# Thirty of thirty-two head-pair transposes moved from TensorE to the DMA transpose

## The diff under test

Of the 32 units' results, 30 are transposed by one DMA each from `aoi` into `ao`, issued on SyncE's queue behind the unit's division; units 28 and 31 stay on TensorE. The slots of these 30 in `psP`, their four TensorE transposes and their VectorE copies are gone. SyncE's instructions are put in the order of the steps. In the first pair the rotations of groups 4 and 5 come behind the first division, in its steps 4 and 5, and not ahead of the loop. The table of fillers gives the first step of each second unit 6 or 5 matmuls where it had 4 or 3, and takes them from the steps behind it.

```diff
-        MATMULS.append([4, 2, 2] + [4, 2, 2, 2, 2, 2, 2] + [4, 2, 2, 2, 3, 3, 2, 3, 3, 3, 3]
+        MATMULS.append([4, 2, 2] + [6, 1, 1, 2, 2, 2, 2] + [4, 2, 2, 2, 3, 3, 2, 3, 3, 3, 3]
                        + [4, 2, 2, 2, 2, 3, 3, 2, 3, 3, 3, 3, 3, 3, 4])
-        AFTER.append({0: [("ao", 4 * _p - 1, 0)], 1: [("ao", 4 * _p, 0)], 3: [("ao", 4 * _p + 1, 0)],
-                      7: [("ao", 4 * _p + 2, 0)]})
+        AFTER.append({})
     elif _p < NP - 1:
-        MATMULS.append([4, 2, 2] + [3, 1, 1, 1, 1, 1, 0] + [4, 1, 1, 2, 0, 2, 2, 2, 2, 2, 2]
+        MATMULS.append([4, 2, 2] + [5, 0, 1, 0, 1, 0, 1] + [4, 1, 1, 2, 0, 2, 2, 2, 2, 2, 2]
-        AFTER.append({0: [("ao", 4 * _p - 1, 0)], 1: [("ao", 4 * _p, 0)], 2: [("ao", 4 * _p + 1, 0)],
-                      5: [("ao", 4 * _p + 2, 0)]})
+        AFTER.append({})
     else:
-        AFTER.append({0: [("ao", 27, 0)], 1: [("ao", 28, 0)], 7: [("ao", 29, 0)], 16: [("ao", 30, 0)]})
+        AFTER.append({1: [("ao", 28, 0)]})
+DIVIDE_AT = {U_LAST[u] + (1 if ic == 0 else 0): u for u, (p, ic) in enumerate(UNITS)}
+BY_PE = (28, 31)
 ...
+                            if a == 0:
+                                t.wait_ge(s_pev, SLOT["ao", 28, 0] + 1)
+                                t.wait_ge(s_ao[0], 16 * 14)
+                                t.wait_ge(s_ao[1], 16 * 14)
+                            else:
+                                t.wait_ge(s_ao[a // 4 % 2], 16 * 15)
 ...
-            for g in range(3, 6):
-                rotate(0, g)
+            rotate(0, 3)
 ...
-                if u >= 2:
-                    v.wait_ge(s_pmm, SLOT[("ao", u - 2, 0)] + 1)
+                if u - 2 in BY_PE:
+                    v.wait_ge(s_pmm, SLOT["ao", u - 2, 0] + 1)
+                elif u >= 2:
+                    v.wait_ge(s_ao[u % 2], 16 * (u // 2))
 ...
+                if n in (4, 5):
+                    rotate(0, n)
 ...
-            for e in range(4, 64):
-                swap(e)
+            def unit_move(u):
+                p, ic = UNITS[u]
+                sy.wait_ge(s_on, u + 1)
+                sy.dma_start_transpose(
+                    ao[:, 2048 * p + 512 * ic:2048 * p + 512 * ic + 512].rearrange("p (a b) -> p a b", a=4),
+                    aoi[u % 2][:, :]).then_inc(s_ao[u % 2], 16)
+            swap(4)
+            swap(5)
+            for n, (p, ic, k) in enumerate(STEPS):
+                for kind, a, g in finished(p, n - SP * p):
+                    if kind == "qk":
+                        swap(8 * a + g)
+                if n in DIVIDE_AT and DIVIDE_AT[n] not in BY_PE:
+                    unit_move(DIVIDE_AT[n])
 ...
```

More of the change, by code:

```diff
@@ L70 @@
                        + [6, 6, 7, 6, 5, 5, 6, 5, 5, 6, 5, 5, 6, 5, 5])
-        AFTER.append({0: [("ao", 27, 0)], 1: [("ao", 28, 0)], 7: [("ao", 29, 0)], 16: [("ao", 30, 0)]})
+        AFTER.append({1: [("ao", 28, 0)]})
     assert sum(MATMULS[_p]) == 8 * len(FILLERS[_p]) and len(MATMULS[_p]) == SP
-del AFTER[0][0]
 def pieces(p, s):
@@ L242, in _build_nc @@
         s_t2 = [sem("s_t20"), sem("s_t21")]
+        s_ao = [sem("s_ao0"), sem("s_ao1")]
         s_swp = [sem(f"s_swp{k}") for k in range(5)]
@@ L398, in filler @@
                         if half == 0 and a % 4 == 0 and m0 == 0:
-                            t.wait_ge(s_pev, SLOT["ao", 28 + a // 4, 0] + 1)
+                            if a == 0:
[4 more added lines that the diff above has]
+                                t.wait_ge(s_ao[a // 4 % 2], 16 * 15)
                             t.wait_ge(s_wo, 8 * 16)
@@ L910, in sync, with reload @@
                     swap((j - 11) // 2 + 1)
-            for e in range(4, 64):
-                swap(e)
-                if e == 10:
+            def reload(a):
+                sy.dma_start(ax[a][:, :], x_t[128 * a:128 * (a + 1), :]).then_inc(s_ax[a], 16)
+            def unit_move(u):
[12 more added lines that the diff above has]
+                    unit_move(DIVIDE_AT[n])
+                if n == 15:
                     sy.dma_start(bob[:, :], bass.AP(bo_t, 0, [[0, 128], [1, 1024]])).then_inc(s_bo, 16)
-                if e == 18:
+                if n == SP:
                     sy.dma_start(murb[:, :], mur_t[:, :]).then_inc(s_mu, 16)
                     sy.dma_start(mukb[:, :], muk_t[:, :]).then_inc(s_mu, 16)
[L919 to L927, removed]
+                if n == SP * (NP - 1) + 5:
+                    sy.wait_ge(s_pmm, SLOT["qk", 7, 7] + 1)
+                    for a in range(7, 11):
+                        reload(a)
+                if n == SP * (NP - 1) + 12:
+                    sy.wait_ge(s_rope, 64)
+                    for a in range(11, 15):
+                        reload(a)
             def second_move(a):
```

## What the kernel has to compute

```python
x = x + attn(layernorm(x))          # x: (8, 2048, 1024) float32
x = x + ffn(layernorm(x))

def attn(x):                        # 16 heads of 64
    q, k, v = heads(x @ Wq), heads(x @ Wk), heads(x @ Wv)
    q, k = rope(q), rope(k)
    sim = where(causal, q @ k.T * 64 ** -0.5, -inf)
    return merge(softmax(sim) @ v) @ Wo + bo

def ffn(x):
    x_prev = shift_by_one_row(x)
    xr, xk = mu_r * x + (1 - mu_r) * x_prev, mu_k * x + (1 - mu_k) * x_prev
    return sigmoid(xr @ W_r) * (square(relu(xk @ W_k)) @ W_v)
```

## Baseline

| | |
|---|---|
| time, median of 3 runs | 643.95 us |
| the profiled execution's own time | 643.65 us |
| its span on the slowest core | 642.1 us |
| TensorE matmuls busy | 594.4 us (93%) |
| ScalarE busy | 407.2 us (63%) |
| VectorE busy | 344.3 us (54%) |
| GpSimd busy | 146.0 us (23%) |
| chain that ended last | TensorE 79%, VectorE 7%, DMA 5%, issue 5%, ScalarE 2% |

### One profiled run, no edit

How to read it: one execution, slowest core, us unless ns; L and a number is a source line. 1 busy time by engine, 2 the same in 40 slices (tenths; PEclk the granted TensorE clock), 3 DMA queues, 4 the chain that set the end, 5 groups by cost and what they waited for, 6 DMA issues and landing times.

```text
span 642.1 us, 14663 instructions; the slowest of 8 cores (639.2 to 642.1 us)
## 1 busy us (share of the span) xinstructions
PE 594.4 (93%) x4773; PEld 273.1 (43%) x4864; DVE 344.3 (54%) x675; ACT 407.2 (63%) x486; POOL 146.0 (23%) x227
## 2 busy tenths in 40 slices
PE   0799799999999999899999999999999999999996
PEld 0344344444444444344444444444444444444442
DVE  2566443553544644535555454856994934755206
ACT  2697567777777677698787985466335637452260
POOL 3000521121111211211412112335420610704300
PEclk9999989999999999999999999999999999999999
DMA  8963832131031030232332323891597410601203
GB/s 179 218 205 124 114 51 58 27 55 28 20 59 27 22 56 26 38 56 48 59 62 50 55 49 81 173 199 34 90 158 114 123 76 1 198 2 42 90 1 131
DMA packets 45241, 51.34 MB, mean 80 GB/s; under 512 B 23152, under 2 KB 33392, under 8 KB 45168
## 3 DMA queue, kind: packets, MB, share of 16 engines
q1 hardware_dynamic: 35520, 34.63, 18.7%
q0 software_dynamic: 9216, 14.68, 16.4%
q10 hardware_dynamic: 432, 1.08, 0.5%
HBM read 44.08 MB, written 8.39 MB: 82 GB/s over the span
## 4 chain that ended last, share of the span: by engine, by line
PE 79%; DVE 7%; DMA 5%; issue 5%; ACT 2%; DVEq 0%; SPq 0%; ACTq 0%
PE psP L292 14%; PE psO L353 13%; PE psS L346 12%; PE psS L451 6%; PE psS L467 6%; PE psP L316 5%; DMA ax<-x 4%; PE psO L459 4%; PE psS L459 4%; PE psP L300 4%; PE psO L467 2%; PE psO L451 2%; PE psS L300 2%; PE psS L316 2%; ACT er L553 1%
## 5 line engine op out<-in xcount | busy, mean ns | idle before, releaser
L553 ACT ACTIVATE er<-psS 128x1024 bf16<-128x1024 f32 (+1 forms) x288 | 276.1, 977 | 99.5 <-PE psS L346 73.4
L859 POOL TENSOR_SCALAR_AFFINE_SELECT em<-er 128x256 bf16<-128x256 bf16 x128 | 56.1, 455 | 270.6 <-ACT er L553 237.8
L353 PE MATMUL psO<-vsb,er 128*128 128x65 bf16 x1920 | 107.5, 194 | 6.2 <-DVE aoi L679 5.8
L346 PE MATMUL psS<-qt,kt 64*128 64x512 bf16 (+3 forms) x640 | 109.6, 355 | 2.2 <-ACT er L553 0.9
L353 PEld LDWEIGHTS psO<-vsb,er 128*128 128x128 bf16 x1920 | 77.7, 97 | 54.0 <-issue 50.4
L621 DVE CAST qraw<-psP 128x512 bf16<-128x512 f32 x64 | 44.1, 690 | 94.2 <-PE psP L292 94.2
L292 PE MATMUL psP<-h1t,wq 128*128 128x512 bf16 x229 | 68.9, 383 | 6.5 <-DVE ao L687 3.0
L346 PEld LDWEIGHTS psS<-qt,kt 64*128 64x128 bf16 x640 | 28.6, 93 | 94.2 <-issue 88.9
L292 PE MATMUL psP<-h1t,wk 128*128 128x512 bf16 x235 | 66.0, 379 | 1.9 <-DVE vsb L699 1.0
L886 POOL TENSOR_TENSOR ax<-ax,vtmp 128x512 f32<-128x512 f32 x24 | 40.2, 1707 | 82.2 <-DVE vtmp L814 82.2
L573 ACT ACTIVATE rsb<-psS 128x512 bf16<-128x512 f32 x24 | 14.3, 596 | 58.9 <-PE psS L451 55.9
(11 more groups left out here) (83 smaller groups left out, 695.6 us busy)
## 6 DMA issues: line engine op xcount, KB each, us to landing
ax<-x SPq DMA_DIRECT2D x16, 512.0 KB, 7.7
swp<-qraw SPq DMA_DIRECT2D x256, 32.0 KB, 1.9
out<-ax SPq DMA_DIRECT2D x16, 512.0 KB, 2.9
xri<-x SPq DMA_DIRECT2D x9, 512.0 KB, 4.4
wvsb<-wv POOLq DMA_DIRECT2D x16, 128.0 KB, 7.7
wk<-wk POOLq DMA_DIRECT2D x8, 256.0 KB, 4.2
wq<-wq POOLq DMA_DIRECT2D x8, 256.0 KB, 4.4
wosb<-wo POOLq DMA_DIRECT2D x8, 256.0 KB, 4.0
```

Of the source, the lines that this page charges most:

```text
L346: ins = t.matmul(psS[n % 2][:, 512 * h + c0:512 * h + c0 + 512 - r0], kt[p % 2][64 * h:64 * h + 64, 128 * J:128 * J + 128], qt[p % 2][64 * ...
L353: return t.matmul(psO[:, 512 * h + 65 * b:512 * h + 65 * b + 65], weights, vsb[:, 1040 * J + 130 * p + 64 * h:1040 * J + 130 * p + 64 * h ...
L553: a.activation(er[n % 4][:, :].rearrange("p (a b) -> p a b", a=2)[:, :, 0:w], psS[n % 2][:, :].rearrange("p (a b) -> p a b", a=2)[:, :, 0: ...
L859: g.affine_select(em[d][:, :].rearrange("p (a b) -> p a b", a=2), er[n % 4][:, :].rearrange("p (a b) -> p a b", a=2)[:, :, c0:c0 + 128], [ ...
```

## On the chip

The kernel now needs 2.5% less time.

The changed kernel takes 627.66 us (median of 4 runs) against 643.95 us: the ratio is 0.9748 with a 95% interval of 0.9716 to 0.9780, 16.2 us less.

The account below looks back on a forecast made before the run. The prediction took TensorE, 93% busy, to bound attention. Savings of 8 us (transposes), 3.5 us (copy waits) and about 3.5 us (division waits) made 15 us, less 2 us: 13 us, 643.95 to 631 us, range 625 to 640.

Parts of the forecast that it names:

- Thirty groups of transposes at 0.32 us: TensorE's stream in attention: thirty groups of four transposes cost 9.6 us, counted as 8 us.
- 3.5 us of waits for their copies: Filler banks waiting for the copy into the transposed tile: 4.3 us, counted as 3.5 us because two TensorE units remain.
- The rows that gave 4.3 us: Profile rows of TensorE's waits for the copy into the transposed tile: 3.0 + 0.8 + 0.5 = 4.3 us.
- A few transposes stand where ScalarE has the longer step: Attention's transposes: because of these few, 8 us of the 9.6 us were counted.
- Moving two rotations and filling the second units' first steps save 3.5 us together: Waits for the division, 5.8 us in eight places, 3.2 us in one: both changes should save about 3.5 us.
- The two more matmuls in the second units' first step: Second units' first steps: with the two moved rotations, they save about 3.5 us of waits for the division.
- The transposing DMAs are off the path: SyncE's queue: landing after 3.1 us in the median, buffer wanted at least ten steps later, so should be off the path.
- the strongest way to a slower time: DMAs delay swaps or land late; TensorE waits about 1 us in each of 30 units: about 660 us; slower 0.05.
- Two us taken off for other limits: Whole sum: 2 us off the 15 us for steps that then meet ScalarE or the division's own latency.
- the value given: The predicted time of the changed kernel: 631 us.

## Review

### Why the prediction was right, and which of its terms were not

The main cause of the measured 16.2 us is that TensorE, which sets the pace of attention, lost 30 groups of four transposes with the filler banks that they occupied: with these moved to the DMA and nothing else changed, the kernel took 632.12 us where the kernel before took 642.53 beside it (by ratio, 10.0 us less), and its three stretches of attention behind the second division, 367.3 us before, were 11.9 us shorter on every core. The 1.9 us between the two figures are within the spread of that kernel's times (630.72 to 636.45 us); in its profiled execution one core lost 3.6 us in the second layer. The VectorE copies went with the transposes, and no run separates the two. The second cause is the moving of two rotations: alone it took the kernel from 642.53 to 638.41 us, by ratio 4.4 us less. The new table of fillers added nothing: with the old one put back into the changed kernel it took 626.58 us, against 627.66 with the new, and the ratios to the kernel before, 0.9749 and 0.9748, do not differ.

1. *Thirty groups of transposes at 0.32 us, of which 8 us count, and 3.5 us of waits for their copies: 11.5 us.* The sum was right (11.9 us), but in part by luck, because the waits for the copies were hardly there. The rows that gave 4.3 us are those of the slowest core, whose trace, like that of one other core, has 4773 matmuls to 4864 weight loads; the other six have 4864 of both. Behind these waits the first matmuls have no record, so that a wait looks longer and seems to end with the copy. The same place on the slowest core and on core 1, before:

```profile
142.52 0.38 PE L292 MATMUL psP<-h1t,wq 128*128 128x512 bf16 x1 [0.69 <-DVE ao L687]
```

```profile
140.75 0.59 PE L292 MATMUL psP<-h1t,wq 128*128 128x512 bf16 x2 [0.47 <-DVE qraw L621]
```

On the six complete cores the copies are waited for in one place in all of attention, 0.4 us, and the emptying of a filler bank (`qraw`) in eleven, 4.4 us. This second wait is one that the slots of transposes made: the banks alternate between two, so that behind such a slot the next filler needs the bank that the last filler has just left. With the DMAs alone it is gone, so that about as much was saved as foreseen, for another reason.

In units 1 to 15, with the DMAs alone, 14 groups at 0.32 us are 4.5 us, and TensorE's waits fell by 1.9 us. The waits before on core 1, then those with the DMAs alone:

```profile
PE psP L292 <- DVE qraw L621: 3.0, 7, 0.6
PE psO L353 <- DVE aoi L679: 0.9, 3, 0.3
```

```profile
PE psO L354 <- DVE aoi L687: 2.0, 3, 0.7
```

Together that is 6.4 us of the 7.4 us by which the stretch is shorter (0.53 us a unit). Of the last 1.0 us some 0.7 lie in TensorE's busy time, which fell by more than the groups' 4.5 us, from 169.98 us on core 1 to 164.73; the rest is open. The prediction also left out that a wait that goes can come back at the next one: the wait for the division rose from 0.9 to 2.0 us; that this is because TensorE now comes to it earlier is argued, not shown.

2. *A few transposes stand where ScalarE has the longer step.* In pairs 4 to 6 the 12 groups were worth 2.5 us (putting them back on TensorE, with the old table) to 2.8 us (taking them off the kernel before), 0.21 to 0.23 us each instead of 0.53. There ScalarE is busy for 100.9 of 120.6 us (84%), where it has 130.9 of 174.2 us (75%) in units 1 to 15. That ScalarE's step hides the remainder is argued from these shares; no run isolates it. What ended there in waits for the banks (1.0 us on the six complete cores) came back at the division, whose wait rose from 1.5 to 2.7 us. The idea that followed from the two traces alone, that the transposes there are hidden altogether, was wrong: the little that this stretch saved in the changed kernel (0.8 us on the slowest core) was 2.8 us saved and 2.0 us lost under the new table, up to 2.9 us on other cores.

3. *Moving two rotations and filling the second units' first steps save 3.5 us together, of 5.8 us of waits for the division.* Too small: the rotations alone saved 4.4 us. The wait for the first division was cut from 3.17 to 0.60 us, as foreseen, but behind it TensorE's granted clock had been 0.50 from 80 to 86 us on the slowest core, at 1.2 GHz; with the rotations moved it is 1.00, at 2.4 GHz. Where one core of the kernel with the DMAs alone kept the full clock after a wait of 2.7 us, the stretch between the first two divisions took 7.73 us, against 9.18 and 10.47 us on two cores that lost it. The prediction read the wait from its row and did not look at the clock behind it. The Trainium skill, "TensorE: Matmul & The Clock Gate", Part 1, says that TensorE's clock has these two levels and that idleness brings the lower; the trace agrees, with 0.50 after the wait of 3.17 us and 1.00 behind the wait of 0.60 us.

4. *The two more matmuls in the second units' first step have a share in these 3.5 us.* They have none in sum. They fill the wait for the division (6.0 us with the old table, 3.0 with the new), but that is worth 0.95 us in units 1 to 15, and in pairs 4 to 6 the same table costs 0.6 to 2.9 us, by the core.

5. *The transposing DMAs are off the path.* Their buffers were never waited for. Yet the strongest way to a slower time, that they hold up the swaps until VectorE rotates too late, did occur, at a smaller price: under the new table a swap that met the transposing DMA and two loads of weights took 6.78 us to land, and a score waited 1.95 us for a rotation. With the 12 units of these pairs left untransposed the stretch of units 15 to 27 fell from 118.4-120.7 to 117.7-117.9 us. With the old table no price of the DMAs can be seen: the stretch is 117.8 us on all cores, and no score waits for a rotation.

6. *Two us taken off for other limits.* In the sum nothing is left of them: 11.9 us of the thirty transposes and 4.4 us of the rotations make 16.3, against 16.2 measured. The limits were met, as the longer waits for the division and the cheaper transposes in pairs 4 to 6 show, but the 11.9 us already hold them. So the 3.3 us below the value given are these 2 us, 0.4 us more for the transposes with their waits, and 0.9 us more for the rotations with the clock.

### What to carry to other kernels

Where an engine is busy nearly all the time, count what leaves its stream, and then ask for each wait which wait stands behind it: of the waits that went here, part came back at the division. Before a wait's cause is read from one core, compare its counts of matmuls and weight loads and read a second core: here the rows of the slowest core named the copy where six others named the emptying of the bank. Read the granted clock behind any long wait of TensorE: here the wait's own length was not its whole price. And when a table that spreads work is retuned together with another change, time the two apart: here the table won 0.95 us in four pairs and lost up to 2.9 us in three, most where a swap, two loads and a transposing DMA fell within the same five microseconds.

### What the runs showed of the hardware

A transposing DMA of 128x512 bf16 within SBUF held its queue for 1.19 us and landed after 3.5 us in the median; one of 128x1024 held it for 1.24 us and landed after 3.1 us in the kernel before. In the median half the data did not land earlier; in the fastest case it did by 0.4 us (2.3 against 2.7). The traffic beside them was not the same. The Trainium skill, "DMA: Bandwidth & Descriptors", section "Latency and other measured facts", gives 261 GB/s as the effective bandwidth of one kernel's transposing DMAs with a non-contiguous middle dimension; by that figure 128 KB would be an estimated 0.5 us. The measured landing is seven times that estimate.

The clock's fall is not a matter of the wait's length alone: it fell to 0.50 after waits of 2.7 us on two cores of the kernel before, and with the thirty transposes moved alone it stayed at 1.00 on one core after a wait of 2.68 us and fell on three after the same 2.68 us. In the second layer of that kernel it fell to 0.55 on one core after a wait of 2.07 us.
